# Scores two steps at a time, and the output of a head pair split by GpSimd in a fused graph-attention kernel

## The diff under test

At each even step TensorE makes the scores of two coming steps, on four banks, ahead of the transposes; before, it made one step's scores each step, behind the transposes. VectorE makes the logits one step further ahead. The output of a pair, with its bias, is copied out of bank 7 by ScalarE into `o_raw`, and the bank is free from there. GpSimd makes the high half (a copy) and the low half (a subtraction) from `o_raw`; before, ScalarE wrote the high half and VectorE the low half, both from the bank. `o_raw` lies on the memory of `o_lo`. Of GpSimd's splits, five stand in its loop of steps and three behind it, each of these followed by one scattered addition.

```diff
@@ gpsimd
+            def split_o(p):
+
+                pool.wait_ge(o_taken, p + 1)
+                s = slice(p * N, (p + 1) * N)
+                g.tensor_copy(o_hi[:, s], o_raw[:, s]).then_inc(o_hi_made, 1)
+                pool.wait_ge(o_hi_made, p + 1)
+                g.tensor_tensor(o_lo[:, s], o_raw[:, s], o_hi[:, s], ALU.subtract).then_inc(o_ready, 1)
+
             for g_ in range(PAIRED):
+                if g_ > TAKE and (g_ - TAKE - 1) % NT == 0:
+                    split_o((g_ - TAKE - 1) // NT)
                 pool.wait_ge(rsum, g_ + 1)
...
+            for p in range((PAIRED - TAKE - 2) // NT + 1, H // 2):
+                split_o(p)
+                send_count(counted_to)
+                counted_to += 1
             for c in range(counted_to, EC):
                 send_count(c)
@@ scalar
             def take_o(p):
 
                 act.wait_ge(pv_done, 2 * NT * (p + 1))
-                a.activation(o_hi[:, p * N:(p + 1) * N], bank[7][:, 0:N], ACT.Identity,
-                             bias=bias_col[:, 5 * KT + p:5 * KT + p + 1]).then_inc(o_hi_made, 1)
+                a.activation(o_raw[:, p * N:(p + 1) * N], bank[7][:, 0:N], ACT.Identity,
+                             bias=bias_col[:, 5 * KT + p:5 * KT + p + 1]).then_inc(o_taken, 1)
@@ vector
-            def take_o_lo(p):
-
-                v.wait_ge(o_hi_made, p + 1)
-                s = slice(p * N, (p + 1) * N)
-                d.scalar_tensor_tensor(o_lo[:, s], bank[7][:, 0:N], bias_col[:, 5 * KT + p:5 * KT + p + 1],
-                                       o_hi[:, s], ALU.add, ALU.subtract).then_inc(o_ready, 1)
...
             for g in range(TURN, PAIRED + TAKE):
                 if g - 1 in WO_STEPS:
                     next_lo(U_WO + WO_STEPS.index(g - 1))
-                if g >= TAKE and (g - TAKE) % NT == 0:
-                    take_o_lo((g - TAKE) // NT)
-                if EARLY <= g + 1 < PAIRED:
-                    logits(g + 1)
+                if EARLY <= g + 2 < PAIRED:
+                    logits(g + 2)
                 if g - TURN < PAIRED:
                     take_pt_lo(g - TURN)
@@ tensor, weigh_v and the loop of steps
                     if n % (2 * NT) == 0 and p >= 1:
-                        pe.wait_ge(o_ready, p)
+                        pe.wait_ge(o_taken, p)
...
+                if g % 2 == 0 and EARLY <= g + 2 < PAIRED:
+                    scores(g + 2)
+                    scores(g + 3)
                 if g - TURN < PAIRED:
                     turn_p(g - TURN)
-                if EARLY <= g + 2 < PAIRED:
-                    scores(g + 2)
```

More of the change, by code:

```diff
@@ L140, in build @@
         o_lo = sb("o_lo", ACTS, F32R, z1b + 2 * ACTS * 4)
+        o_raw = sb("o_raw", ACTS, F32, z1b + 2 * ACTS * 4)
         a_cnt = sb("a_cnt", R * NT * N, F32, z1)
@@ L271, in build @@
         o_hi_made = sem("o_hi_made")
+        o_taken = sem("o_taken")
         o_ready = sem("o_ready")
```

## The computation

```python
# L0: attention over 384 nodes, 16 heads of 64; L1: relational graph convolution, 8 relations
q = x @ wq.T + bq;  k = x @ wk.T + bk;  v = x @ wv.T + bv
q2 = (q @ wiq.T + biq).reshape(N, H, D).transpose(1, 0, 2)     # k2, v2 likewise
scores = jnp.einsum('hnd,hmd->hnm', q2, k2) * scale + mask[None]
attn = jax.nn.softmax(scores, axis=-1)
out = jnp.einsum('hnm,hmd->hnd', attn, v2).transpose(1, 0, 2).reshape(N, OUT_F)
x = _layernorm(x + out @ wo.T + bo)
# then 8 relations: mean over the edges of each kind, times weight[r]; gate; second layernorm
...
```

## The kernel as it stood

| | before |
|---|---|
| median of 3 runs | 788.72 us (786.93 to 792.52) |
| the profiled execution: its own time, its span | 790.13 us, 788.4 us |
| PE busy | 751.7 us, 95% |
| DVE busy | 387.8 us, 49% |
| ACT busy | 297.6 us, 38% |
| POOL busy | 400.0 us, 51% |
| the chain that ended last, by engine | PE 70%, DMA 13%, POOL 7%, issue 4%, ACT 2%, DVE 2% |

### One profiled run, no edit

The page is one execution under the profiler, slowest core; times in us unless marked ns, Lnnn a source line. Parts: engine busy times, 40 slices in busy tenths (PEclk is TensorE's granted clock), DMA queues, the critical chain, the costliest instruction groups (busy, mean ns, idle before and its releaser), DMA issues.

```text
span 788.4 us, 10611 instructions
## 1 busy us (share of the span) xinstructions
PE 751.7 (95%) x3744; PEld 651.8 (83%) x3744; DVE 387.8 (49%) x796; ACT 297.6 (38%) x464; POOL 400.0 (51%) x266
## 2 busy tenths in 40 slices
PE   7999999999979999697999999999999999999994
PEld 5999999997657788586888888888888888878873
DVE  6699984446357956625132231424132423122975
ACT  5554333333437943343223332233322333223322
POOL 5045688854477854333344444444444444435941
PEclk8999999999989999999999999999999999999997
DMA  8994444464210064652323333223322233324302
GB/s 328 380 303 134 127 117 130 133 175 126 55 1 1 2 214 107 233 201 82 124 90 102 106 106 102 87 103 106 106 100 92 102 106 106 104 83 140 128 27 81
DMA packets 34327, 97.58 MB, mean 124 GB/s; under 512 B 12086, under 2 KB 12087, under 8 KB 33782
## 3 DMA queue, kind: packets, MB, share of 16 engines
q1 hardware_dynamic: 24336, 92.42, 34.3%
q0 software_dynamic: 9616, 4.61, 4.3%
q10 hardware_dynamic: 342, 0.13, 0.1%
HBM read 89.59 MB, written 7.55 MB: 123 GB/s over the span
## 4 chain that ended last, share of the span: by engine, by line
PE 70%; DMA 13%; POOL 7%; issue 4%; ACT 2%; DVE 2%; ACTq 0%; POOLq 0%; DVEq 0%
PE bank L1164 20%; PE bank L1166 20%; PE bank L1165 20%; DMA count_table<-found,place_at 12%; PE bank L1393 4%; PE bank L1390 4%; POOL count_table L527 3%; POOL mask_table L503 1%; POOL late_table L515 1%; DMA mask_table<-mask_value,place_at 1%; ACT prob L692 1%; POOL prob L549 1%; DMA erow_i<-edges 1%; PE bank L1352 1%; PE bank L1222 1%
## 5 line engine op out<-in xcount | busy, mean ns | idle before, releaser
L474 POOL TENSOR_TENSOR w_lo<-raw,w_hi 128x1024 fp32r<-128x1024 f32 x85 | 210.9, 2485 | 227.6 <-ACT w_hi L617 182.8
L617 ACT ACTIVATE w_hi<-raw 128x1024 fp32r<-128x1024 f32 x104 | 110.0, 1057 | 206.6 <-PE bank L1166 199.6
L1166 PE MATMUL bank<-w_hi,mean_lo 128*128 128x512 f32 x384 | 150.7, 392 | 0.0
L1165 PE MATMUL bank<-w_lo,mean_hi 128*128 128x512 f32 x384 | 150.5, 392 | 0.0
L1164 PE MATMUL bank<-w_hi,mean_hi 128*128 128x512 f32 x384 | 149.4, 389 | 0.8 <-DVE mean_lo L1112 0.8
L1109 DVE TENSOR_TENSOR bank<-bank,rcount 128x384 f32<-128x384 f32 x64 | 36.2, 566 | 195.1 <-PE bank L1393 194.8
L527 POOL DMA_INDIRECT count_table<-found,place_at x51 | 84.6, 1659 | 58.3 <-DMA count_table<-found,place_at 51.8
L1166 PEld LDWEIGHTS bank<-w_hi,mean_lo 128*128 128x128 f32 x384 | 72.0, 188 | 15.2
L1164 PEld LDWEIGHTS bank<-w_hi,mean_hi 128*128 128x128 f32 x384 | 72.1, 188 | 14.8 <-DVE mean_lo L1112 1.2
L1165 PEld LDWEIGHTS bank<-w_lo,mean_hi 128*128 128x128 f32 x384 | 72.0, 188 | 13.9
L841 DVE TENSOR_TENSOR w_lo<-raw,w_hi 128x1024 fp32r<-128x1024 f32 x56 | 68.6, 1225 | 29.4 <-ACT w_hi L588 16.3
(11 more groups left out here) (186 smaller groups left out, 1389.0 us busy)
## 6 DMA issues: line engine op xcount, KB each, us to landing
raw<-weights SPq DMA_DIRECT2D x144, 512.0 KB, 3.3
count_table<-nothing SPq DMA_DIRECT2D x8, 576.0 KB, 6.3
a_hi<-count_table SPq DMA_DIRECT2D x1, 4608.0 KB, 14.7
keys_b<-key_row POOLq DMA_DIRECT2D x1, 1728.0 KB, 14.6
xt_raw<-x_t SPq DMA_DIRECT2D x4, 384.0 KB, 7.5
keys_a<-key_row POOLq DMA_DIRECT2D x1, 1536.0 KB, 9.5
x<-x_nat SPq DMA_DIRECT2D x1, 1536.0 KB, 6.5
out_dram<-result SPq DMA_DIRECT2D x6, 256.0 KB, 2.0
```

Source lines behind the costliest of these rows:

```text
L474: g.tensor_tensor(w_lo[:, s], raw[:, s], w_hi[:, s], ALU.subtract).then_inc(lo_split, 1)
L617: a.activation(w_hi[:, s], raw[:, s], ACT.Copy).then_inc(hi_split, 1)
L1165: mm(dst, l_hi, r_lo, start=False, stop=False)
L1166: return mm(dst, l_lo, r_hi, start=False, stop=stop)
```

## Expected

No engine alone was taken to limit the loop; GpSimd's chain of scattered additions was taken to set the stage's end. Moving it 1 to 2 us ahead gave 788.7 - 1.5, about 787.2 us, range 783.5 to 791.5.

## Timing with the edit

New time over old: 1.0071, so slower.

| | before | after |
|---|---|---|
| median | 788.06 us (782.17 to 793.25, 20 runs) | 792.50 us (790.59 to 798.86, 20 runs) |
| ratio after to before | | 1.0071, 95% interval 1.0046 to 1.0096 |
| the profiled execution, its span | 788.4 us | 788.9 us |

The change makes the kernel 0.71% slower by the ratio, about 5.6 us (4.4 us between the medians): outside the range given, and on the other side of no change. The two profiled executions are only 0.5 us apart. That is luck of the pair: GpSimd's loop begins about 5 us earlier in the one of after, ahead of anything the change touches: its first multiplication starts at 211.70 us, against 217.28 us before.

What follows compares the result with a forecast made beforehand.

Steps and rivals of the forecast that it cites:

- the end of the stage is set by GpSimd's additions and the power behind them, not by the loop: Behind the attention loop: GpSimd's chain of scattered additions runs until 321.96 us, where the norm's power can begin.
- behind the addition beside the load of x they come one each 3.3 us: GpSimd's chain of additions: 7.97 us for the one beside the load of x, then one each 3.3 us.
- this chain moves ahead with the loop by 1 to 2 us: GpSimd's additions move only as far as the loop's end on GpSimd, or the load of x, moves ahead: 1 to 2 us.
- the last three splits mostly fit in the flight of an addition: GpSimd behind its loop: the last three splits of pair outputs mostly fit in the flight of a 3.3 us scattered addition.
- five splits, 9.5 us, meet 10 us of GpSimd's spare time and so cost half of a gain: Attention loop: five pairs at 1.9 us each nearly fill GpSimd's spare 10 us over 40, eating half the gain or more.
- the loop gains at best 3 to 4 us, from bank 7 and the paired scores: Attention loop: 3.7 us of VectorE operations, most of 2.7 us bank waits and another microsecond go; at best 3 to 4 us.
- The strongest way to the other side: Attention loop: GpSimd saturates, probabilities come late, TensorE waits at each pair's transposes, additions end 4 us later: 793 us.

## Review

### Why the prediction was wrong

The prediction was a gain of 1.5 us, 787.2 us in a range of 783.5 to 791.5 us. The kernel took 792.5 us against 788.06 us, 0.71% slower.

**The main cause.** The first layernorm's power is computed on GpSimd behind a chain of 51 scattered additions, each sent only when the one before has landed, about 3.3 us apart. The end of the kernel follows the last of them, 468.0 to 471.0 us later, in the traces of both kernels and of the six variants that send all 51. The change put the splits of the pairs' outputs into the same queue. From the addition of step 7 of the attention loop to the last one the traces show 77.8 us before and 81.6 us after, and another 1.7 us lie behind the last addition (468.0 and 469.7 us to the end), where TensorE's clock fell in the trace of after (last section). With the last five additions taken out of both kernels, the loss was gone: 783.24 us with the change, 784.04 us without. So the loss goes through this chain. It is lengthened in two ways, each of which a run shows alone:

- *Work in front of it.* Five copies and subtractions of the same size, on spare memory in the loop of the kernel before, made it slower by a ratio of 1.0067 (1.0030 to 1.0105), although nothing waited for them. There the power came at 326.55 us, right behind the last addition, with VectorE's variance ready at 322.06 us. TensorE's waits for normalised probabilities rose as well, from 0.2 to 1.3 us in the 55 us behind the addition of step 7, so part of this may go round through a slower loop.
- *A wait in front of it.* The last pair's split stands ahead of the last six additions and waits 3.94 us for the end of the attention loop. The kernel before with such a wait alone, and no work moved, had a ratio of 1.0039 (1.0011 to 1.0066).

With the last pair given back to VectorE, so that the other splits stay and the wait goes, the ratio was 1.0036 (1.0009 to 1.0063). The two ways alone add up to more than the whole, 0.67% and 0.39% against 0.71%. Their intervals are wide, and how they share the loss stays open.

**Point by point.**

1. *That the end of the stage is set by GpSimd's additions and the power behind them, not by the loop*: right, and the most useful thing read from the trace. In the changed kernel VectorE had the variance at 313.84 us, and the power came at 320.76 us, behind the last addition. The lines that make it, in the trace of before and in that of after:

```profile
319.13 0.15 DVE L1049 TENSOR_SCALAR vare<-mv 128x1 f32<-128x1 f32 x1
...
313.69 0.15 DVE L1056 TENSOR_SCALAR vare<-mv 128x1 f32<-128x1 f32 x1
```

   They start 76.5 and 76.1 us behind the addition of step 7: the path over the other engines was not longer in the changed kernel, the chain of additions alone was. One reading of the chain was off: that behind the addition beside the load of x they come one each 3.3 us. Before already, one more took 6.65 us to land:

```profile
306.87 6.65 DMA count_table<-found,place_at
```

2. *That this chain moves ahead with the loop by 1 to 2 us*: this is the step that failed. It was sized by what the other engines would gain, while the change put work and a wait into the queue that the chain itself stands in. It got 3.8 us longer from the addition of step 7 to the last.
3. *That the last three splits mostly fit in the flight of an addition*: right for the first, wrong for the other two. A split of 1.5 us fits, but the wait ahead of it does not: with 1.37 us of it the next addition went out 4.7 us behind the one before, with 3.94 us of it 7.3 us, not 3.3. The question to ask was when the input of the last split is ready. The order of the program gave it: only after the last step of the loop.
4. *That five splits, 9.5 us, meet 10 us of GpSimd's spare time and so cost half of a gain*: the price per split was about right (0.97 and 1.14 us for its two operations, 0.95 us assumed for each), the conclusion not. Between the additions of steps 7 and 21 the traces show

```profile
242.59:281.25 38.66, 37.15 (x252) 28.84 (x253) 34.85 (x111) 33.27 (x92) 30.04 (x35) 1.00 0.13 11
```

for the kernel before, and for the changed one

```profile
237.58:278.40 40.82, 35.95 (x251) 28.98 (x250) 31.96 (x100) 34.05 (x95) 37.53 (x46) 1.00 0.29 66
```

   (columns: stretch, us, then busy time of TensorE, its weight loads, VectorE, ScalarE, GpSimd). GpSimd's busy time rose by 7.5 us, its idle time fell by 5.3 us, from 8.6 to 3.3, and the stretch got 2.2 us longer. Idle time spread over a loop in bits between waits was not free time here: GpSimd was busy for 37.5 of 40.8 us, and the additions went out later.
5. *That the loop gains at best 3 to 4 us, from bank 7 and the paired scores*: wrong in size. Without the last five additions the change was worth 0.8 us, less than can be told from zero. The 2.7 us of waits for bank 7 became 2.4 us of waits for ScalarE's copy (with the split alone and the scores one step at a time it was 0.3 us, so that half of the idea held by itself), and TensorE's waits for the low halves of the transposed probabilities rose from 0.6 to 3.0 us, all in the 55 us behind the addition of step 7. The paired scores without the split gave 1.0023 (0.9991 to 1.0055), no gain.
6. *The strongest way to the other side, 793 us, by a saturated GpSimd and late probabilities at TensorE's transposes*: the time was nearly the measured one, with the additions ending 3.8 us later. Its mechanism held in kind: GpSimd was saturated, and in the 55 us behind the addition of step 7 TensorE's weight loads waited 1.8 us for normalised probabilities, against 0.2 us before:

```profile
PEld bank L1236 <- POOL prob L549: 0.2, 1, 0.2
...
PEld bank L1243 <- POOL prob L561: 1.8, 2, 1.4
```

   But it was not through TensorE's waits that the time was lost: without the last five additions the changed kernel had the same 1.8 us of them, and no loss. Where one engine's queue sets the end and the change adds to that queue, this side is not the unlikely one.

The Trainium skill, in "PSUM — Partial Sum Buffer", section "Engine vs sequencer instructions", says that the queues of ScalarE, VectorE and GpSimd are strict first in, first out. The traces agree: with only a wait put ahead of it, an addition whose predecessor had gone out at 292.38 us went out at 299.97 us, after 6.03 us of waiting for VectorE. The Trainium skill's page "DMA: Bandwidth & Descriptors", section "Rules for kernel authors", says to wait for the earlier DMA's semaphore where an accumulating DMA meets another access of the same bytes; by that rule the kernel can't simply send its additions side by side where two of them can fall on the same count. No run here tried that.

### What to carry to other kernels

- Before work is moved to an engine with idle time, look at what that engine does behind it. A chain of dependent transfers needs little busy time, so the engine looks half idle, and yet each operation or wait put in its queue can delay the chain. Here the chain set the end, and the engine with the most idle time was the dearest place.
- For each operation moved, ask when its input is ready, not only how long it takes. The last one of a loop has its input when the loop ends, and all that stands behind it in the queue starts there.
- Compare traces from a common event, not from zero: here the two profiled spans were 0.5 us apart and the medians 4.4 us, since the starts of the loop differed by 5 us. It holds for windows too: between 225 and 300 us of each trace the waits for normalised probabilities seemed to fall from 5.8 to 3.9 us, and counted from the same addition they rose.

### What the runs showed of the hardware that was not expected

TensorE's granted clock fell behind its wait for the first normalised tile. In the changed kernel it waited 7.12 us for the first normalised tile, and the eight transposes behind it took 1.97 us together, against 1.09 us in the kernel before, where the wait was 2.86 us; the six matmuls that followed came up to 0.43 us apart instead of 0.23 us. By stretch, the second of the kernel before and then both of the changed one:

```profile
320.00:330.00 10.00, 5.54 (x28) 4.09 (x27) 5.71 (x10) 5.16 (x6) 4.46 (x4) 1.00 0.65 234
...
310.00:320.00 10.00, 5.88 (x26) 4.52 (x25) 6.39 (x14) 0.00 (x0) 5.04 (x4) 1.00 0.12 0
320.00:330.00 10.00, 5.78 (x20) 4.67 (x20) 2.21 (x3) 4.75 (x6) 2.94 (x4) 0.66 0.78 289
```

The granted clock (the number behind GpSimd's busy time) is 0.66 in the last row, a mean over the levels of 1.2 and 2.4 GHz; before it was 1.00 there. From the last row of the norm's shift (322.67 us before, 321.47 us after) to the first matmul of the next product (329.63 and 330.36 us) it took 1.9 us longer, more than the 1.2 us by which the last addition was ahead in this trace. So a chain that ends late costs its own delay and sometimes this on top. With the scores paired and the split left as before, the clock fell to the same 0.66 behind a wait of only 2.76 us, while in the kernel before it stayed at 1.00 behind 2.86 us: the length of the wait alone doesn't decide it, and what does stays open. In the five other variants with all 51 additions the wait was 4.0 to 8.1 us and the clock fell each time; with the last five additions left out it was 0.23 us in both kernels, the clock stayed at 1.00, and the transposes took 1.09 us.
